# Two thirds of GpSimd's depthwise products made by ScalarE, through a ring of two buffers

**Profiler page.** The page is one execution under the profiler, slowest core; times in us unless marked ns, Lnnn a source line. Parts: engine busy times, 40 slices in busy tenths (PEclk is TensorE's granted clock), DMA queues, the critical chain, the costliest instruction groups (busy, mean ns, idle before and its releaser), DMA issues.

```text
span 10122.3 us, 123620 instructions
## 1 busy us (share of the span) xinstructions
PE 7918.0 (78%) x35840; PEld 4070.5 (40%) x35840; DVE 7887.2 (78%) x8369; ACT 4866.8 (48%) x8731; POOL 6041.0 (60%) x2317
## 2 busy tenths in 40 slices
PE   4676777967767678676776977767769599999999
PEld 2343343434334344343343433434334244444444
DVE  5776776967677678776777877767768799999999
ACT  2444443434445443444444434444444566666666
POOL 4999995079999920999999039999950000000000
PEclk7888888978888888888888988888889699999999
DMA  3000002910000057010000840000016133333333
GB/s 135 29 36 34 29 33 94 307 42 36 33 29 37 27 185 235 27 38 33 29 33 29 273 147 30 34 31 36 33 68 237 40 99 93 97 100 94 97 99 91
DMA packets 656197, 812.91 MB, mean 80 GB/s; under 512 B 25038, under 2 KB 420302, under 8 KB 654293
## 3 DMA queue, kind: packets, MB, share of 16 engines
q1 hardware_dynamic: 655964, 810.11, 24.6%
HBM read 508.02 MB, written 301.99 MB: 80 GB/s over the span
## 4 chain that ended last, share of the span: by engine, by line
issue 37%; POOL 32%; PE 26%; DVE 3%; ACT 1%; DVEq 0%; POOLq 0%; DMA 0%; SPq 0%; ACTq 0%
POOL arena L633 22%; PE ps L1184 12%; POOL arena L626 8%; PE ps L1187 6%; PE ps L1190 3%; PE ps L1088 3%; PE ps L962 1%; ACT arena L883 1%; POOL arena L606 1%; DVE arena L1398 1%; DVE arena L1404 1%; DVE arena L1411 0%; DVE ps L1279 0%; DVE arena L1389 0%; PE ps L1108 0%
## 5 line engine op out<-in xcount | busy, mean ns | idle before, releaser
L1279 DVE SCALAR_TENSOR_TENSOR ps<-arena,dw,ps 128x1024 f32<-128x1024 f32 (+1 forms) x3136 | 3813.9, 1275 | 1691.6 <-ACT ps L729 1674.7
L962 PE MATMUL ps<-arena 128*128 128x512 f32 x6912 | 3426.6, 640 | 1593.1 <-POOL arena L606 1592.9
L626 POOL TENSOR_SCALAR arena<-arena,dw 128x1024 f32<-128x1024 f32 (+1 forms) x1024 | 2891.7, 2827 | 0.0
L962 PEld LDWEIGHTS ps<-arena 128*128 128x128 f32 x6912 | 1340.3, 205 | 2980.9 <-issue 2838.2
L633 POOL TENSOR_TENSOR arena<-arena 128x1024 f32<-128x1024 f32 (+1 forms) x1024 | 2398.6, 2342 | 10.0
L718 ACT ACTIVATE arena<-ps,bias_u 128x512 f32<-128x512 f32 x1152 | 786.7, 683 | 2803.7 <-PE ps L962 2803.7
L606 POOL TENSOR_TENSOR arena<-arena 128x1536 f32<-128x1536 f32 x128 | 437.7, 3421 | 1393.7 <-ACT arena L699 1393.7
L1184 PE MATMUL ps<-arena 128*128 128x512 f16 x5376 | 1233.2, 380 | 14.0 <-ACT arena L906 14.0
L1088 PE MATMUL ps<-arena 128*128 128x512 f32 x2304 | 1052.2, 603 | 5.5 <-ACT arena L834 5.5
L899 ACT ACTIVATE arena<-arena 128x128 f32<-128x128 f32 x1536 | 633.7, 484 | 662.3 <-issue 649.9
L1184 PEld LDWEIGHTS ps<-arena 128*128 128x128 f16 x5376 | 522.1, 97 | 790.2 <-issue 222.5
(11 more groups left out here) (177 smaller groups left out, 8020.7 us busy)
## 6 DMA issues: line engine op xcount, KB each, us to landing
arena<-in_x SPq DMA_DIRECT2D x224, 768.0 KB, 5.7
arena<-in_x SPq DMA_DIRECT2D x64, 1536.0 KB, 6.7
arena<-v_scratch SPq DMA_DIRECT2D x128, 768.0 KB, 6.4
x_scratch<-arena SPq DMA_DIRECT2D x128, 768.0 KB, 4.5
arena<-x_scratch SPq DMA_DIRECT2D x384, 256.0 KB, 4.1
out<-arena SPq DMA_DIRECT2D x384, 256.0 KB, 3.0
v_scratch<-arena SPq DMA_DIRECT2D x180, 512.0 KB, 3.1
arena<-in_x SPq DMA_DIRECT2D x12, 2048.0 KB, 7.1
```

Source lines behind the costliest of these rows:

```text
L626: nc.gpsimd.tensor_scalar(part, ubuf[:, m, r0 + dy:r1 + dy, dx:dx + W], dw[:, m, 3 * dy + dx:3 * dy + dx + 1], None, ALU.mult).then_inc(po ...
L962: ins = mm(ps[:, 4 + t % 2, :], wc[:, k, P * m:P * (m + 1)], xin[:, odd, k, TILE * j:TILE * (j + 1)], start=(k == 0), stop=(k == G - 1))
L1279: V.scalar_tensor_tensor(out=dst if last else acc, in0=ubuf[:, m, r0 + dy:r1 + dy, dx:dx + W], scalar=dw[:, m, 3 * dy + dx:3 * dy + dx + 1 ...
```

**Timings so far.**

- time before, median of 3: 10121.03 us (10119.7 to 10121.47)
- profiled execution, its own time: 10124.11 us
- its span: 10122.3 us
- busy, share of the span: PE 7918.0 us (78%), DVE 7887.2 (78%), POOL 6041.0 (60%), ACT 4866.8 (48%)
- GpSimd's products in the ring, line 626: 1024 of 2827 ns mean, 2891.7 us
- GpSimd's additions, line 633: 1024 of 2342 ns mean, 2398.6 us
- GpSimd's normalisations, line 606: 128 of 3421 ns mean, 437.7 us
- chain that ended last, shares: issue 37%, POOL 32%, PE 26%, DVE 3%, ACT 1%
- busy from 800.00 to 905.50 us (105.5 us): PE 78.10, DVE 72.02, ACT 46.23, POOL 104.65; granted clock 0.85

**Computes.**

```python
x_norm = _layernorm_c(x, ln1_w, ln1_b)          # x: (4, 384, 128, 128) f32
q = _dwconv3x3(_conv1x1(x_norm, wq), dwq)       # 9 taps a channel
k = _dwconv3x3(_conv1x1(x_norm, wk), dwk)
v = _dwconv3x3(_conv1x1(x_norm, wv), dwv)
...
q = q / jnp.maximum(jnp.linalg.norm(q, axis=-1, keepdims=True), EPS_NORM)
k = k / jnp.maximum(jnp.linalg.norm(k, axis=-1, keepdims=True), EPS_NORM)
attn = jnp.einsum('bndl,bnel->bnde', q, k) * scale[None]
```

**Modification.** In each of GpSimd's two chunks of a block, the centre product and the first two tap products stay on GpSimd (these two in buffer 2 of the ring); the other six are made by ScalarE into buffers 0 and 1 in turn, and a new semaphore says when. All additions stay on GpSimd, each behind the one before. ScalarE makes products for chunk 5 behind tiles 4, 5, 8, 9, 10 and 11, and for chunk 8 behind tiles 13 and 14 and behind tiles 0 to 3 of the next block. The two normalisations move from behind steps 4 and 6 of chunk 8 to behind steps 1 and 3. The store of chunk 8's result stands in the next block's turn of the DMA queue.

```diff
@@ -39,7 +39,9 @@
 DVE_CHUNKS = tuple(m for m in ORDER if m not in POOL_CHUNKS)
 ND = len(DVE_CHUNKS)
 HALF_NT = NT // 2
-POOL_OPS = 1 + 2 * NT
+POOL_OWN = 2
+POOL_OPS = 1 + POOL_OWN + NT
+ACT_PRODS = NT - POOL_OWN
 TURNS = RB * 6 // 4
 
 CENTRE_AT = (5, 8, 10, 13, 15)
@@ -52,6 +54,8 @@
 TURN_AT = {7: 0, 8: 1, 9: 2, 11: 3, 12: 4, 14: 5, 16: 6, 17: 7}
 LATE_TURN_AT = {0: 8, 1: 9, 2: 10, 3: 11, 4: 12}
 SQUARE_AT = {6: 0, 11: 1, 12: 2, 14: 3, 16: 4, 17: 5}
+PROD_AT = {4: (0, 2), 5: (0, 3), 8: (0, 4), 9: (0, 5), 10: (0, 6), 11: (0, 7), 13: (1, 2), 14: (1, 3)}
+LATE_PROD_AT = {0: (1, 4), 1: (1, 5), 2: (1, 6), 3: (1, 7)}
 QUAD = 32
 
 WIN = [((P * a) // HEAD * HEAD, -(-(P * (a + 1)) // HEAD) * HEAD) for a in range(G)]
@@ -277,6 +281,7 @@
         tap_done = sem("tap_done")
         chunk_done = sem("chunk_done")
         pool_step = sem("pool_step")
+        prod_ready = sem("prod_ready")
         tail_centre = sem("tail_centre")
         tail_tap = sem("tail_tap")
         tail_stored = sem("tail_stored")
@@ -445,16 +450,17 @@
                     sp.dma_start(dst.rearrange("p a n -> p (a n)"), accv[:, g, r0 * W:r1 * W]).then_inc(v_stored[g], 16)
 
                 def first(n, i, odd, half, idx):
+                    if i != 0:
+                        prev = 0 if i == 1 else None if i is None else i - 1
+                        sp.wait_ge(pool_step, pool_count(n - 1, 1))
+                        sp.sem_inc(passed, 1)
+                        store_v(n - 1, prev, idx - 1, POOL_CHUNKS[1] // 3)
+                        sp.wait_ge(chunk_done, chunk_count(n - 1, ND - 1))
+                        sp.sem_inc(passed, 1)
+                        store_v(n - 1, prev, idx - 1, 0)
                     sp.wait_ge(pool_step, pool_count(n, 0))
                     sp.sem_inc(passed, 1)
                     store_v(n, i, idx, POOL_CHUNKS[0] // 3)
-                    if i != 0:
-                        sp.wait_ge(chunk_done, chunk_count(n - 1, ND - 1))
-                        sp.sem_inc(passed, 1)
-                        store_v(n - 1, 0 if i == 1 else None if i is None else i - 1, idx - 1, 0)
-                    sp.wait_ge(pool_step, pool_count(n, 1))
-                    sp.sem_inc(passed, 1)
-                    store_v(n, i, idx, POOL_CHUNKS[1] // 3)
                     if i is None or i < NB - 2:
 
                         sp.wait_ge(u_ready, n * U_TILES + U_TILES)
@@ -463,6 +469,9 @@
                         sp.dma_start(xin[:, odd], xb[:, :, cols]).then_inc(x_in[odd], 16)
 
                 blocks(sp, b, 2, first)
+                sp.wait_ge(pool_step, pool_count(b * NB + (NB - 1), 1))
+                sp.sem_inc(passed, 1)
+                store_v(b * NB + (NB - 1), NB - 1, NB - 1, POOL_CHUNKS[1] // 3)
                 sp.wait_ge(chunk_done, chunk_count(b * NB + (NB - 1), ND - 1))
                 sp.sem_inc(passed, 1)
                 store_v(b * NB + (NB - 1), NB - 1, NB - 1, 0)
@@ -614,25 +623,26 @@
                 done = pool_count(n, c) - POOL_OPS
                 pool.wait_ge(u_evicted, n * U_TILES + (HALVES * (ORDER.index(m) + 1) + 2))
                 pool.wait_ge(v_stored[m // 3], n * 16 + 16)
-                pool.wait_ge(pool_step, done)
                 pool.sem_inc(passed, 1)
                 nc.gpsimd.tensor_scalar(acc, ubuf[:, m, r0 + 1:r1 + 1, 1:W + 1], dw[:, m, 4:5], None, ALU.mult
                                         ).then_inc(pool_step, 1)
-                step, last = 1, 1
-                for z in range(NT + 1):
-                    if z < NT:
-                        dy, dx = TAPS[z]
-                        part = prod[:, z % 3, r0 * W:r1 * W].rearrange("p (r w) -> p r w", w=W)
+                step = 1
+                for z in range(NT):
+                    dy, dx = TAPS[z]
+                    part = prod[:, 2 if z < POOL_OWN else z % 2, r0 * W:r1 * W].rearrange("p (r w) -> p r w", w=W)
+                    if z < POOL_OWN:
+                        if z > 0:
+
+                            pool.wait_ge(pool_step, done + step)
+                            pool.sem_inc(passed, 1)
                         nc.gpsimd.tensor_scalar(part, ubuf[:, m, r0 + dy:r1 + dy, dx:dx + W],
                                                 dw[:, m, 3 * dy + dx:3 * dy + dx + 1], None, ALU.mult).then_inc(pool_step, 1)
                         step += 1
-                    if z > 0:
-
-                        pool.wait_ge(pool_step, done + max(last, step - 1))
-                        part = prod[:, (z - 1) % 3, r0 * W:r1 * W].rearrange("p (r w) -> p r w", w=W)
-                        nc.gpsimd.tensor_tensor(acc, acc, part, ALU.add).then_inc(pool_step, 1)
-                        step += 1
-                        last = step
+                    else:
+                        pool.wait_ge(prod_ready, n * (2 * ACT_PRODS) + (c * ACT_PRODS + z - POOL_OWN + 1))
+                    pool.wait_ge(pool_step, done + step)
+                    nc.gpsimd.tensor_tensor(acc, acc, part, ALU.add).then_inc(pool_step, 1)
+                    step += 1
                     if z in between:
                         between[z]()
                 assert step == POOL_OPS
@@ -643,8 +653,8 @@
 
                 def first(n, i, odd, half, idx):
                     chunk(n, i, 0)
-                    chunk(n, i, 1, {} if i == NB - 1 else {4: lambda: normalise(n + 1, 1 - odd, 0),
-                                                            6: lambda: normalise(n + 1, 1 - odd, 1)})
+                    chunk(n, i, 1, {} if i == NB - 1 else {1: lambda: normalise(n + 1, 1 - odd, 0),
+                                                            3: lambda: normalise(n + 1, 1 - odd, 1)})
 
                 blocks(pool, b, 2, first)
 
@@ -728,6 +738,17 @@
                 act.wait_ge(u_evicted, n * U_TILES + (HALVES * (ORDER.index(m) + 1) + 2))
                 A(ps[:, 2 * s:2 * s + 2, :].rearrange("p a (r w) -> p (a r) w", w=W)[:, r0:r1],
                   ubuf[:, m, r0 + 1:r1 + 1, 1:W + 1], ACT.Copy, scale=dw[:, m, 4:5]).then_inc(centre_ready, 1)
+
+            def product(n, i, c, z):
+
+                m = POOL_CHUNKS[c]
+                r0, r1 = rows_of(i)
+                dy, dx = TAPS[z]
+                start = pool_count(n, c) - POOL_OPS
+                act.wait_ge(u_evicted, n * U_TILES + (HALVES * (ORDER.index(m) + 1) + 2))
+                act.wait_ge(pool_step, start + (z + 2 if z >= 4 else z - 3))
+                A(prod[:, z % 2, r0 * W:r1 * W].rearrange("p (r w) -> p r w", w=W), ubuf[:, m, r0 + dy:r1 + dy, dx:dx + W],
+                  ACT.Copy, scale=dw[:, m, 3 * dy + dx:3 * dy + dx + 1]).then_inc(prod_ready, 1)
 
             def square(n, i, odd, idx, c):
                 r0, r1 = rows_of(i)
@@ -784,6 +805,10 @@
                             centre(n, CENTRE_AT.index(t), i, odd)
                         if t in LATE_CENTRE_AT and i != 0:
                             centre(n - 1, len(CENTRE_AT) + LATE_CENTRE_AT.index(t), before(i, 1), 1 - odd)
+                        if t in PROD_AT:
+                            product(n, i, *PROD_AT[t])
+                        if t in LATE_PROD_AT and i != 0:
+                            product(n - 1, before(i, 1), *LATE_PROD_AT[t])
                         if Y_AT <= t < Y_AT + 2 * G and more:
                             make_y(n + 1, 1 - odd, half + odd, [t - Y_AT])
                         if t in SQUARE_AT and i != 0:
@@ -795,6 +820,8 @@
                 for k in range(TURN_AT[U_TILES - 1] + 1, TURNS):
                     evict_turned(n - 1, None, k)
                 centre(n, ND - 1, None, 1)
+                for c, z in LATE_PROD_AT.values():
+                    product(n, None, c, z)
 
                 act.wait_ge(pool_step, pool_count(n, 1))
                 for m in range(M9):
```

**Predicted.** GpSimd was taken to bound the kernel at 95.4 us a block; VectorE's floor of 69.2 us plus 6 us of coupling gave 75.5 us, 20 us less; 63 x 20 = 1260 us off 10121 gave 8860 us, range 8600 to 9150 us.

**After the run.** Faster: a run takes 12.0% less time than it did.

The kernel after took 8909.2 us in the median (8906.93 to 8910.26), against 10120.67 us before: a ratio of 0.8803, 95% interval 0.8787 to 0.8818. That is 1211.5 us less; forecast were 8860 us.

What follows compares the result with a forecast made beforehand.

Steps and rivals of the forecast that it cites:

- GpSimd's own work: In a block of the kernel before, GpSimd is never idle over 0.21 us and sets the 95.4 us.
- GpSimd's own part: GpSimd's block after losing 12 products (34.0 us): about 61.4 us, and some 2 us more for additions following each other directly.
- The new floor: VectorE without its two waits for centre products (18.46 and 7.70 us) needs 69.2 us a block, the least possible.
- ScalarE's work: ScalarE's 12 added passes of some 1.13 us: 13.6 us more on 41.8 us a block, still not the longest.
- The coupling: In-order queues tie four engines: products wait for ring buffers, additions for products made one per tile; 6 us a block.
- TensorE: TensorE's work in a block: 70.6 us at a granted clock of 0.85, less at a higher clock.
- the gain of a mean block: Each block gains 20 us, the last of an image somewhat less; 63 x 20 = 1260 us in all.
- The way to the other side: ScalarE waits on the ring of two at every product: 28 us of stalls, block 97 us, 10220 us; slower: chance 0.03.

**Why the prediction was right.**

**What bounds the kernel before.** The prediction took GpSimd's own work, 95.4 us a block with no idle time over 0.21 us, as the bound. That is the main cause of the result: 12 products of 2.83 us left the engine whose queue was full from end to end, and a block fell from 95.4 to 75.15 us. GpSimd's own part was put at 61.4 us and some 2 us for additions that follow each other directly; it measured 61.55 us busy and 0.4 us of waits for itself, so that the 2 us did not come. The place of the normalisations gives none of it: with only the two normalisations moved earlier in the kernel before, the time stayed at 10123.2 us (ratio 0.9997) and a block at 95.42 us, with GpSimd busy for 94.85 of it. With six products moved in place of twelve, GpSimd was busy for 78.58 us of a block of 85.33 us, and the kernel took 9461 us against 8909 us. Two things stay untried. The products were not moved with the normalisations at their old place, so how much of the 1211.5 us needs the new place as well is open. And the new place of the store in the DMA queue is in the kernel after and in every run built from it and was not tried by itself; no wait of an engine for a store shows in a block of the kernel before (807.33 to 902.72 us) or after (752.77 to 827.92 us).

**What the products cost on each engine.** A product, which has one tensor as input, took 2.83 us on GpSimd, longer than GpSimd's addition of two tensors (2.35 us), and 1.14 us on ScalarE. So products were the dearer work on GpSimd and cheap on ScalarE. The Trainium skill, "GPSIMD Engine Reference", section "Engine selection", says that GpSimd is about half as quick as VectorE with two inputs and nearly at line rate with one. This trace agrees on the order for two inputs (an addition 2.35 us, against 1.27 us for a tap on VectorE, which multiplies and adds at once), but not for one, where the 2.83 us decide.

**The new floor.** It was put at VectorE's 69.2 us a block, from 95.4 us less its two waits. With ScalarE's products left out of the computation the kernel took 8465.7 us and a block 68.75 us, with VectorE busy for 68.47.

**ScalarE's work.** 12 products were put at 13.6 us a block, "still not the longest". They take 872.6 us in all, 13.6 us a block, and ScalarE is busy for 55.4 us of 75.15. That work by itself costs next to nothing: with the products made and no waits between the engines the kernel took 8535.4 us, with the products left out 8465.7 us. Of these 70 us, 55.5 are in one short instruction of VectorE that takes 1195 ns in the mean in place of 328 (the last section has what it ends with).

**The coupling.** The prediction put 6 us a block on in-order queues, ring waits and products made one per tile, without a sum for it, so 75.5 us a block. The measured block is 75.15 us, 6.4 us above the one without products. The mechanism was named; that the size came so near is luck, as nothing that was read gave it. The runs show what the 6.4 us are. Without waits between ScalarE and GpSimd the time is 373.8 us lower. With only GpSimd's waits for products put back it rises by 127.0 us, and ScalarE's waits for a free ring buffer, on top of them, bring the other 246.8 us. The ring wait is short (2.5 us a block) and stands at a bad place: behind tile 8, ahead of the next block's scaled input, TensorE's statistics (its sums over the channels for the next normalisation) and VectorE's third centre product, which ScalarE makes behind them. There VectorE waits 3.9 us; without ScalarE's ring waits it waited 1.0 us a block in all. The chain that ended last takes this way, and it also takes the one over the second normalisation and tile 1: with the second normalisation placed directly behind the first, TensorE's 4.06 us of waiting before tile 1 were gone and the kernel took 8813.8 us, 95.4 us less. No run took away only the wait behind tile 8, so its own price is not shown.

**TensorE.** It was put at 70.6 us a block at a granted clock of 0.85, to shrink at a higher clock. The 70.6 was scaled down from a stretch that is not a whole block; a whole block of the kernel before has 67.99 us of TensorE at 0.86 (in this row: PE, PEld, DVE, ACT, POOL, granted clock, DMA share, GB/s), and the sum did not hang on it:

```profile
807.33:902.72 95.39, 67.99 (x317) 37.63 (x316) 69.03 (x58) 43.23 (x69) 94.82 (x37) 0.86 0.09 33
```

The block after has a granted clock of 0.95 and TensorE busy for 66.46 us; without ScalarE's products the clock is 1.00, its upper level of 2.4 GHz, and the busy time 63.94 us. In the kernel after, tile 1 of 512 pixels comes after 4.06 us of idle time and takes 4.37 us for six passes, where tiles that follow another directly take 2.74 us; the statistics come after 4.35 us and take 4.08 us, where they took 2.83 us in the kernel before. So each of the two waits costs once more behind it, 1.6 and 1.3 us a block, and both pieces of work lie on the chain that ended last.

**What was off.** The gain was multiplied out as 63 blocks of 20 us, 1260 us; measured are 1211.5 us, 49 us short, well inside the range. The mis-sized term is the gain of a mean block: over the fifteen full periods of the first image it is 19.1 us (94.70 to 75.63), where a block of 75.15 us in place of 95.40 gains 20.25. Of the 17.7 us that are missing in these periods against 20.25 us each, four long blocks of 77.3 to 77.6 us make 9.4, and the first period, which gains only 14.4 us (85.2 to 70.8), makes 5.8. In one such long block TensorE's granted clock is 0.91 in place of 0.95: the statistics take 5.35 us in place of 4.08, the tile behind the second normalisation 5.28 in place of 4.37, together 2.2 us of the 2.4 that the block is longer.

**The way to the other side.** As the strongest way to a slower kernel the prediction named ScalarE standing at every product, for 28 us a block in all. That did not come. ScalarE waits 173.1 us in all for ring buffers, 2.7 us a block.

**What to carry to other kernels.**

When one engine's queue is full from end to end and others wait for it, the gain of moving work off it is read as old period less new period, and the new period is the busy time of the next engine plus the waits of the new handshake; the moved work itself can be nearly free. Place a producer that may wait for a buffer behind the work that other engines need, as ScalarE's 2.5 us of waiting a block came with 246.8 us more in the whole kernel, and its 13.6 us of added work a block with at most 70 us; no run here placed that product elsewhere. Once the bound is gone, look again at placements that made no difference before: moving the normalisations gave 0 us while GpSimd was full, and placing the second directly behind the first gave 95 us afterwards.

**What the runs showed of the hardware.**

**A short wait of TensorE has a tail of changing length.** In the kernel after, TensorE's statistics and its tile 1 each stand behind a wait of some 4 us. In a block of 75.15 us they take 4.08 and 4.37 us; here they are in a block of 77.58 us, and below them the windows of that first block, of the next one and of this one (PE, PEld, DVE, ACT, POOL, granted clock, DMA share, GB/s).

```profile
924.68 5.35 PE L971 MATMUL ps<-arena,to_row 128*32 128x128 f32 x96 [4.35 <-ACT arena L692]
963.24 5.28 PE L989 MATMUL ps<-arena 128*128 128x512 f32 x6 [4.06 <-POOL arena L615]
```

```profile
752.77:827.92 75.15, 66.46 (x317) 37.62 (x316) 70.06 (x60) 55.43 (x82) 61.55 (x25) 0.95 0.11 42
827.92:903.01 75.09, 66.42 (x317) 37.59 (x316) 69.30 (x59) 55.31 (x82) 61.58 (x25) 0.95 0.11 42
903.01:980.59 77.58, 68.99 (x317) 39.04 (x316) 70.66 (x60) 55.54 (x82) 61.56 (x26) 0.91 0.10 41
```

The waits are equally long (4.35 and 4.06 us), and the work behind them is longer while the granted clock of the block is lower, 0.91 in place of 0.95. Six passes of one tile take 5.28 us here and 2.74 us where no wait stands before them, nearly twice, as at the lower of the two levels (1.2 and 2.4 GHz). The Trainium skill, "TensorE: Matmul & The Clock Gate", Part 1, names a state in which the clock's gate passes half of the pulses and one in which it passes all; the two durations agree with that.

**A short instruction of VectorE ends with GpSimd's addition.** VectorE's `var` instruction over 128x128 elements, all in SBUF, takes 0.29 us in a block of the kernel without ScalarE's products, where GpSimd stands idle at that time. In the kernel after and in the one without waits it starts while GpSimd adds two tensors, and it ends 0.15 us after the addition does: at 737.01 behind 736.86 us in the kernel without waits, and at 786.30 behind 786.15 us in the kernel after, and the same holds, to 0.01 us, for all 22 blocks of these two traces between 400 and 1200 us. GpSimd's row of the first case:

```profile
734.50 2.36 POOL L645 TENSOR_TENSOR arena<-arena 128x1024 f32<-128x1024 f32 x1
```

In the kernel before, between 400 and 1300 us, it starts while GpSimd makes a product and takes 0.28 to 0.88 us, ending well before the product does. Over the whole kernel the instruction costs 21.0 us without ScalarE's products, 76.5 us without waits and 87.0 us in the kernel after. Why it is held is not shown, and no run was made for it.

**ScalarE stops for some 5 us where its longer loop jumps back.** ScalarE then waits for nothing that the profile shows. A row of its timeline after, and the page's rows of one instruction queue, before and after:

```profile
885.48 0.42 ACT L724 ACTIVATE arena<-arena 128x256 f32<-128x256 f32 x1 [5.23 <-issue]
```

```profile
q14 instruction: 124, 1.02, 0.0%
```

```profile
q14 instruction: 203, 1.66, 0.1%
```

This line idled 16 times after, 78.4 us in all; before, "issue" stood for 1.2 us of it. The queue's packets rose from 124 to 203, stayed at 125 with ScalarE's products left out, and were 188 to 203 in every run that had products on ScalarE. The stops come four times an image, two blocks apart (583.10, 734.87, 885.48 and 1038.47 us in the first), always at the first instruction of a block; ScalarE's program goes over ten blocks of an image in five rounds of a loop of two, which jumps back four times. That the code is fetched again there is read from these counts and was not tried by itself. The Trainium skill, "Advanced Engine Details and Errata", section "ISA Cache", says that an engine but TensorE holds two pieces of code of 256 instructions each; packets that appear only when ScalarE's code grows agree with it, and no run here shows the size.

The stop is hidden in the kernel after: the block that holds the third of them takes 75.09 us, no longer than the one before it. It ends at 885.48 us, just before the second normalisation does (886.46 us), on which tile 1 has to wait anyway. Where that normalisation comes earlier, directly behind the first, the stop shows: in the first image the blocks with the last three stops took 75.51, 75.75 and 75.83 us, the two between them 74.02 and 74.20 us.
